# Softmax reciprocals on GpSimd as a power of minus one, with the expert weight casts dealt three to a query tile

## What was changed

The reciprocal of tiles 0 to 30 moves from VectorE to GpSimd. VectorE signals when it has added the sums (`zs`), GpSimd raises the 128x512 tile to the power of minus one in place, and signals in turn (`zr`); VectorE scales the heads in step 29 of the next tile instead of step 9, and waits for that signal first. GpSimd's queue runs in order, so the powers get fixed places in it: for tiles 0 and 1 after shared casts 9 and 12, then one after every third expert cast up to cast 86; casts 87 to 95 follow without one. Tile 31 keeps VectorE's reciprocal. The size and number of the casts are unchanged.

```diff
--- before.py
+++ after.py
@@ -139,6 +139,7 @@
     sb("R1", [128, 16], F32, 5280)
     sb("bv", [128, NP], F32, 5344)
 
+    sb("NEG1", [128, 8], F32, 5472)
     sb("QP0", [128, 2048], BF16, 12128)
     kf = 16224
     sb("XH", [128, 8, 4096], BF16, kf)
@@ -213,7 +214,7 @@
 def semaphores(nc, S):
     for s in ("const", "idb", "wc", "st", "xn", "tp", "ted", "tea", "k0", "k0e", "v0", "v0e",
               "s0", "s0e", "ng", "gt", "bor", "unit", "free", "qk", "exp", "pv", "cp",
-              "hd", "ee", "bvx", "castS", "castE", "sw", "io",
+              "hd", "zs", "zr", "ee", "bvx", "castS", "castE", "sw", "io",
               "to", "tx", "tn", "tt", "t3", "t2", "th", "tr", "tg", "hw", "hs", "hx", "o2",
               "y2", "mb", "rank", "e12", "idx", "oh", "ohp", "pad", "tokw", "xb", "xt", "xe",
               "a3", "a1", "sil", "hm", "ht", "he", "o", "oe", "sc"):
@@ -309,8 +310,17 @@
     GP.wait_ge(S["xin"][5], 32)
     load_kq(GP, E, S, 1)
     load_v(GP, E, S, 1)
+
+    def inverse(P):
+        GP.wait_ge(S["zs"], P + 1)
+        GP.tensor_tensor(out=E["RZ"][:], in0=E["RZ"][:],
+                         in1=E["NEG1"][:, 0:1].to_broadcast([128, 512]),
+                         op=ALU.pow).then_inc(S["zr"], 1)
+
     for k in range(NCAST_S):
         cast_shared(GP, E, S, k)
+        if k in (9, 12):
+            inverse((k - 9) // 3)
     GP.wait_ge(S["castS"], 16 * NCAST_S)
     for k in range(NCAST_E):
         n, i = divmod(k, 13)
@@ -326,6 +336,8 @@
             if n == 3:
                 load_v(GP, E, S, 3)
         cast_expert(GP, E, S, k)
+        if k % 3 == 2 and k < 87:
+            inverse(2 + k // 3)
 
 
 def proj_pe(nc, E, S):
@@ -806,8 +818,10 @@
             VE.drain()
         for c in range(2):
             o = 64 * a + 32 * c
-            VE.tensor_tensor(out=E["RZ"][o:o + 32, :], in0=E["RL"][64 * a:64 * a + 32, :],
-                             in1=E["RL"][64 * a + 32:64 * a + 64, :], op=ALU.add)
+            op = VE.tensor_tensor(out=E["RZ"][o:o + 32, :], in0=E["RL"][64 * a:64 * a + 32, :],
+                                  in1=E["RL"][64 * a + 32:64 * a + 64, :], op=ALU.add)
+        if a == 1:
+            op.then_inc(S["zs"], 1)
 
     def inverse(half):
         if half == 0:
@@ -818,6 +832,8 @@
     def scaled(P):
         p, t = divmod(P, 4)
         VE.drain()
+        if P < 31:
+            VE.wait_ge(S["zr"], P + 1)
         VE.tensor_tensor(out=E["HDS"][:, p, 512 * t:512 * t + 512], in0=E["CP"][:],
                          in1=E["RZ"][:], op=ALU.mult).then_inc(S["hd"], 1)
 
@@ -891,6 +907,8 @@
         VE.drain().then_inc(S["ee"], 1)
 
     VE.memset(E["LR"][:], 0.0)
+    VE.memset(E["NEG1"][:], -1.0)
+    VE.drain()
     for g in range(1024):
         p, tick = divmod(g, 128)
         P, j = divmod(g, 32)
@@ -899,9 +917,7 @@
                 copies(P - 1)
             if j in (2, 3):
                 sums(j - 2)
-            if j in (5, 7):
-                inverse(j // 2 - 2)
-            if j == 9:
+            if j == 29:
                 scaled(P - 1)
         if p == 7 and tick == 3:
             fixed_split()
```

## The program it belongs to

```python
def _layernorm(x, axis=-1, eps=1e-5):
    m = jnp.mean(x, axis=axis, keepdims=True)
    v = jnp.var(x, axis=axis, keepdims=True)
    return (x - m) / jnp.sqrt(v + eps)
...
        # attention: B=4, L=4096, D=1024, 16 heads of 64
        qkv = jnp.einsum('bld,ed->ble', x, w_qkv) + b_qkv
        q, k, v = jnp.split(qkv, 3, axis=-1)
...
        attn = jax.nn.softmax(jnp.einsum('blhc,bmhc->bhlm', q, k) * SCALE, axis=-1)
        heads = jnp.einsum('bhlm,bmhc->blhc', attn, v).reshape(b, l, d)
        return jnp.einsum('bld,ed->ble', heads, w_o) + b_o + x
...
        # feed-forward: 8 experts of 2048 hidden columns, the best 2 of each token, and a shared one
        logits = jnp.einsum('bsd,de->bse', x, Wr) * SCALE
        _, idx = jax.lax.top_k(logits + rb, K)
...
        h = jnp.einsum('bsd,edh->bseh', x, W1) * jax.nn.silu(jnp.einsum('bsd,edh->bseh', x, W3))
        expert_out = jnp.einsum('bseh,ehd->bsed', h, W2)
        out = jnp.einsum('bsed,bse->bsd', expert_out, w_full)
        hs = jnp.einsum('bsd,dh->bsh', x, Ws1) * jax.nn.silu(jnp.einsum('bsd,dh->bsh', x, Ws3))
        out = out + jnp.einsum('bsh,hd->bsd', hs, Ws2)
        return out
...
    x = x + _L0_attn_ref(_layernorm(x, axis=-1), ...)
    x = x + _L0_ffn_ref(_layernorm(x, axis=-1), ...)
    return x
```

## Where the time went without the edit

| what | value |
|---|---|
| median of 3 runs (lowest to highest) | 2700.74 us (2612.27 to 2936.48) |
| the profiled execution's own time | 2603.58 us |
| its span on the slowest core (core 1) | 2602.0 us |
| spans of the 8 cores | 2532.7 to 2602.0 us |
| mean granted TensorE clock | 0.988 to 0.992 |
| busy: PE, ACT, DVE, POOL | 2436.7, 1363.2, 900.2, 398.0 us |

### Profiler output for the unedited kernel

How to read it: one execution, slowest core, us unless ns; L and a number is a source line. 1 busy time by engine, 2 the same in 40 slices (tenths; PEclk the granted TensorE clock), 3 DMA queues, 4 the chain that set the end, 5 groups by cost and what they waited for, 6 DMA issues and landing times.

```text
span 2602.0 us, 47084 instructions; the slowest of 8 cores (2532.7 to 2602.0 us)
## 1 busy us (share of the span) xinstructions
PE 2436.7 (94%) x17393; PEld 1044.0 (40%) x17393; DVE 900.2 (35%) x1518; ACT 1363.2 (52%) x1452; POOL 398.0 (15%) x438
## 2 busy tenths in 40 slices
PE   4899999999999999898999999999999999989898
PEld 3533333333333332223655444444444444434443
DVE  6625344443435343445752222222222222211221
ACT  4699999999999999997321110011111111111111
POOL 0000000000000000000000000233333333333331
PEclk9999999999999999999999999999999999999999
DMA  8756576667675766798620237716737652952271
GB/s 264 130 106 114 107 114 107 113 114 114 106 114 106 114 114 107 143 204 166 237 107 21 84 120 230 218 26 196 205 95 217 163 109 27 317 140 28 37 231 25
DMA packets 74460, 344.21 MB, mean 132 GB/s; under 512 B 33648, under 2 KB 34064, under 8 KB 59696
## 3 DMA queue, kind: packets, MB, share of 16 engines
q0 software_dynamic: 51648, 264.62, 48.6%
q1 hardware_dynamic: 16352, 67.84, 8.2%
q10 hardware_dynamic: 6240, 8.72, 1.3%
HBM read 803.74 MB, written 161.48 MB: 371 GB/s over the span
## 4 chain that ended last, share of the span: by engine, by line
PE 74%; ACT 9%; issue 4%; another core or an unknown queue 4%; DVE 4%; DMA 3%; DVEq 1%; ACTq 0%; POOL 0%; POOLq 0%
PE PS L423 10%; PE PS L1570 9%; ACT PT L771 9%; PE PS L1555 8%; PE PS L1046 8%; PE PS L1580 8%; PE PS L726 8%; PE PS L633 6%; PE PS L1087 4%; PE PS L647 3%; PE PS L732 3%; PE PS L692 2%; PE PS L1549 1%; DMA bv<-bv 1%
## 5 line engine op out<-in xcount | busy, mean ns | idle before, releaser
L771 ACT ACTIVATE PT<-PS,NEGG 128x1024 bf16<-128x1024 f32 x1024 | 1077.5, 1134 | 13.4 <-PE PS L423 10.9
L1627 ACT ACTIVATE SILH<-PS 128x512 bf16<-128x512 f32 x156 | 93.2, 597 | 888.4 <-PE PS L1570 795.5
L423 PE MATMUL PS<-QP,KP 64*128 64x512 bf16 x2048 | 400.2, 386 | 32.6 <-ACT PT L771 30.9
L1555 PE MATMUL PS<-W2S,HTB 128*128 128x512 bf16 x1248 | 291.2, 388 | 30.8 <-DVE HTB L1646 20.4
L726 PE MATMUL PS<-PT,VA 128*32 128x512 bf16 x4096 | 316.0, 385 | 0.9 <-ACT PT L771 0.9
L1570 PE MATMUL PS<-W13S,XBT 128*128 128x512 bf16 x1248 | 296.5, 381 | 0.0
L1580 PE MATMUL PS<-W13S,XBT 128*128 128x512 bf16 x1248 | 294.8, 379 | 0.0
L423 PEld LDWEIGHTS PS<-QP,KP 64*128 64x128 bf16 x2048 | 103.0, 92 | 422.0 <-issue 421.2
L1656 DVE TENSOR_TENSOR SILH<-PS,SILH 128x512 bf16<-128x512 f32 x156 | 107.8, 691 | 472.4 <-PE PS L1580 370.1
L1046 PE MATMUL PS<-XL2T,SW 128*128 128x512 bf16 x1024 | 222.8, 379 | 2.6 <-DVE HT L1188 2.6
L1442 POOL DMA_INDIRECT W13S<-w13b,IDX x156 | 154.5, 990 | 321.5 <-PE PS L1046 149.6
(11 more groups left out here) (162 smaller groups left out, 2010.6 us busy)
## 6 DMA issues: line engine op xcount, KB each, us to landing
w13b<-w13f POOLq DMA_DIRECT2D x64, 1024.0 KB, 9.3
w2b<-w2f POOLq DMA_DIRECT2D x32, 1024.0 KB, 9.8
XT<-x_kv SPq DMA_DIRECT2D x16, 1024.0 KB, 15.3
wsb<-wsf POOLq DMA_DIRECT2D x14, 1024.0 KB, 9.6
SW<-wsb SPq DMA_DIRECT2D x14, 1024.0 KB, 36.3
XY<-x_kv SPq DMA_DIRECT2D x16, 512.0 KB, 17.0
yscr<-XY SPq DMA_DIRECT2D x16, 512.0 KB, 5.7
x2s<-XL SPq DMA_DIRECT2D x16, 512.0 KB, 3.1
```

The source lines that it names most:

```text
L423: mm = TE.matmul(PS[:, b + a, :], K[64 * a:64 * a + 64, k:k + 128], Q[64 * a:64 * a + 64, q:q + 512], start=True, stop=True, tile_position ...
L771: AC.activation(E["PT"][:, g % NPT, :], PS[:, 2 * (g % 2):2 * (g % 2) + 2, :].rearrange("p a q -> p (a q)"), AF.Exp, bias=E["NEGG"][:, P:P ...
L1555: mm = TE.matmul(PS[:, 4 + h, :], E["HTB"][:, hc, :], E[f"W2S{n % 2}{h}"][:, hc, :], start=(hc == 0), stop=(hc == 15))
```

## Expected

The prediction took TensorE to bound attention and summed 2607 - 5 (reciprocals off VectorE) + 6 (late weight load) + 4 (last head pair) = 2612 us; it predicted 2613 us, range 2597 to 2740.

## Timing with the edit

The changed kernel takes 4873.93 us (median of 10 runs, 4743.12 to 4942.09); the kernel before, run beside it, takes 2594.46 us (median of 10 runs, 2575.28 to 2936.48). The profiled execution took 4797.68 us.

A forecast was written before the change was run, and what follows sets the result against it.

The forecast's parts named there:

- T: Length of one 128x512 power on GpSimd in attention; no row priced it, estimated at 10 us with a wide spread.
- The condition: In attention, GpSimd's cycle of 19.5 + T us fits into the 34 us query tile up to T = 14.5 us.
- strongest rival: A power dearer than 14.5 us makes GpSimd pace every attention tile; slower by over 2% was given 0.35.
- The rival at T = 20 us: In attention, 30 tiles lose 5.5 us each, less 10 us of slack: about 2765 us; slower by over 2% had 0.35.
- 0 to 8 us to the last head pair: In attention's last pair casts take 15 to 17 us, so GpSimd's cycle outgrows three tiles: 0 to 8 us lost.
- The stall for the late weight load: The last head pair's weight load, issued before cast 65, moves later and stalls TensorE near 950 us for 3 to 8 us.
- The gain of 5 us from the reciprocals that left VectorE: In attention, 108 us of work leaves VectorE, but only about 5 us of TensorE's waiting can come back.
- bound by TensorE alone: Inside attention TensorE was taken to bound the kernel, busy 525.4 of 540 us between 160 and 700 us.
- the waits of 29.8 and 5.5 us: TensorE's attention waits, set beside 160 to 700 us: 29.8 us on the exponentials, 5.5 us on VectorE's maxima.

## Review

### Why the prediction was wrong

**The main cause.** One power of a 128x512 f32 tile on GpSimd takes 81.96 us. With the two landings of casts that stand between two powers, GpSimd's queue needs 102 us for a query tile that took 34.0 us, and VectorE waits for it in every tile and TensorE for VectorE. So 31 tiles lose 68.7 us each: 2130 us on core 1, whose span grew from 2602.0 to 4732.3 us. On the other cores attention grew by 2066 to 2118 us. With a multiply in the place of the power (1.034 us, all signals and all casts where the change put them, the reciprocals back on VectorE) the kernel took 2633 to 2635 us.

**The step that failed.** The prediction put T, the length of the power, at 10 us, as a guess above GpSimd's cast of 2048 columns in 1.89 us and VectorE's reciprocal of 512 columns in 3.5 us. It measured 81.96 us, eight times as much. No row priced a power, and the range was drawn as if the guess could be off by a factor of two and not by eight: its upper end was 2740 us, and the median measured lies 2134 us above it. A cast and a reciprocal, other operations and one of them on another engine, bounded nothing.

**The condition held.** The prediction said that the kernel stays level as long as T is under 14.5 us, and, as its strongest rival, that above it GpSimd paces every tile with 19.5 + T us. Four lengths bear it out. With the multiply (1.03 us) and with the power on 64 of the 512 columns (10.56 us) GpSimd keeps up but for a few waits (11.6 and 30.4 us of VectorE's waiting). With the power on 128 columns (20.76 us) a cycle is 39.0 us or more and VectorE waits 28 times. At 81.96 us a cycle is 102.1 us. The loss in the changed kernel follows from this by putting in the measured T. No length between 10.56 and 20.76 us was tried, so the threshold itself is not measured. That the waits for casts are part of the cycle was tried alone: with the full power and the three casts of a tile issued right behind each other a cycle took 88.1 us, and the kernel 4360.03 us in place of 4743.12.

**The rival at T = 20 us was priced too low.** It had 2765 us, from 30 tiles that lose 5.5 us each; with the power on 128 columns (20.76 us) the kernel took 2856.01 us in its one execution. What stands between two powers took more than 19.5 us in two thirds of the cycles, most of all in one with a weight load among its casts and where the casts of the last head pair land late. The cycle was 42.3 us in the mean and up to 53.5, in place of 39.5, so a tile lost 8.3 us and not 5.5.

**The smaller terms.** The prediction gave 0 to 8 us to the last head pair, where casts land late and GpSimd's cycle outgrows three tiles. With the power on 64 columns VectorE waited for GpSimd in just these three tiles, but for 30.4 us, and TensorE behind it for 13.2 us. The stall for the late weight load, put at 3 to 8 us, was 7.6 us with a power of 10.56 us. Forecast for a power of about 10 us were 2612 us; measured with the power on 64 columns, which kept most of VectorE's reciprocals, were 2641.64 to 2649.56 us. A term was missing: the casts no longer end with attention but at about 1330 us, so they run through the output projection, where ScalarE waited 91.8 us for stores of the normalised rows (7.2 us before) and TensorE 24.8 us for ScalarE. From 1222 to 1400 us TensorE finished 719 matmuls in place of 990, at a granted clock of 0.82 in place of 0.98. These readings are from the kernel with the multiply in the place of the power; that the casts cause them is read from the trace and was not isolated. The gain of 5 us from the reciprocals that left VectorE can't be seen in any run: where they left it, the wait for GpSimd hides it. The prediction also read attention as bound by TensorE alone; its own row has ScalarE fuller, 536.0 busy us of 540 against 525.4. And the waits of 29.8 and 5.5 us that it set beside this stretch cover all of attention, 160 to 1220 us. Neither changes the forecast, as VectorE is not the engine that is full.

**Off the path until it isn't.** VectorE was busy 232.2 of 540 us before, and TensorE's waits on it came to a few us, so the reciprocals can have cost the kernel little there; no run took them away alone. The change moved the work from an engine with room to a queue that then needed 102 us for a tile of 34. The instructions of VectorE run in order, so its one wait for GpSimd, 2196.0 us in all, stopped the emptying of PSUM banks, the largest scores and the sums together. TensorE's new waits of 743.8, 547.2, 504.2, 71.9, 71.1 and 69.4 us end on different VectorE instructions and have one cause.

### What to carry to other kernels

Price an operation by its own row before a schedule is built on it: on GpSimd two operations on a tile of the same shape and type, a power and a multiply, differed by a factor of 79. Where an in-order queue carries waits for DMAs and compute, its pace is the sum of both, here 20.1 us of landings and 81.96 us of power, and it has to be held against the time of the stage that feeds it, not only against the delay until the result is picked up. When several waits of the bounding engine end on different instructions of one other engine, look for what that engine itself stood before.

### What the runs showed of the hardware

- The power on GpSimd (f32, exponent minus one, the only one tried) costs by the column: 10.557, 20.757 and 81.957 us for 64, 128 and 512 columns of 128 partitions, so (81.957 - 20.757) / 384 = 0.159 us a column and about 0.35 us beside. Its length hardly moves within a trace (81957 to 81974 ns).
- It takes the same time with one cast in flight at its start (81.96 us) or three (81.95 us). One cast then landed in 8.2 us (median), three together in 22.5 us.
- TensorE's granted clock fell with its idleness. The stretch of attention after, on core 7, and the first part behind it:

```profile
126.00:3341.00 3215.00, 1145.88 (x9894) 358.07 (x9893) 352.85 (x530) 1092.72 (x1028) 2594.11 (x136) 0.66 0.20 39
...
3341.00:3600.00 259.00, 245.47 (x1198) 133.64 (x1197) 115.90 (x273) 55.70 (x82) 6.04 (x10) 0.85 0.56 134
```

A mean of 0.66 lies between the levels of 1.2 and 2.4 GHz (0.5 and 1.0), where before the same stage had 1.00 with TensorE nearly always busy. Within attention this hardly counted: GpSimd set the pace, idle for 0.5 us before all its powers, and TensorE waited for VectorE. On core 7 the clock stayed at 0.83 to 0.86 until about 4200 us although TensorE was busy nearly throughout; from the last scaling of the heads to the end it took 1451.8 us there and 1334.4 us before. On core 1 of the same execution the same part took 1377.2 us, and 1378.5 us before. Core 7 did not keep the lower clock in every execution: in four others of the changed kernel it spanned 4649.7 to 4707.9 us, against 4795.9 here, with a mean clock of 0.766 to 0.769 against 0.742. Why it kept it in this one stays open.
